# Stack loads one half step earlier, and the second layer's norms on GpSimd instead of VectorE

**Profile.** One profiled execution on the slowest core, in us unless ns is written; L12 is line 12 of the kernel. 1 busy time (PEld: TensorE's weight loads), 2 busy tenths in 40 slices (PEclk: granted clock), 3 DMA queues, 4 the chain that ended last, 5 costly groups with the idle time before them and its releaser, 6 DMA issues. The chain is left out here.

```text
span 877.8 us, 30099 instructions
## 1 busy us (share of the span) xinstructions
PE 780.0 (89%) x11511; PEld 724.0 (82%) x11511; DVE 687.1 (78%) x2385; ACT 596.3 (68%) x1298; POOL 580.6 (66%) x617
## 2 busy tenths in 40 slices
PE   3464689999999999999999989999999899888976
PEld 2343478999999998999999989999999898777875
DVE  3674778888787888888887868787888686798973
ACT  3365768878787877787787868787878673454442
POOL 4264646778778787879788868888878573222321
PEclk9855679999999999999999999999999999999999
DMA  6569999788878888789898978879798765110002
GB/s 229 164 139 207 244 199 227 139 151 140 163 141 151 154 146 153 145 151 148 154 154 153 157 129 143 159 152 150 139 157 135 129 109 146 49 50 26 25 2 97
DMA packets 319541, 122.99 MB, mean 140 GB/s; under 512 B 274717, under 2 KB 312613, under 8 KB 319397
## 3 DMA queue, kind: packets, MB, share of 16 engines
q1 hardware_dynamic: 318656, 120.53, 72.2%
q10 hardware_dynamic: 740, 0.54, 0.2%
HBM read 45.53 MB, written 8.39 MB: 61 GB/s over the span
## 5 line engine op out<-in xcount | busy, mean ns | idle before, releaser
L591 POOL TENSOR_TENSOR p_parts<-p,p_parts 128x512 f16<-128x512 f32 x256 | 296.6, 1159 | 134.0 <-ACT p_parts L706 118.3
L846 PE MATMUL psG<-xT,w_gu 128*128 128x128 f16 x3072 | 195.3, 221 | 6.6 <-DVE th_ga_h L1282 6.1
L583 POOL TENSOR_TENSOR hp_lo<-th_ga_h,hp_hi 128x512 f16<-128x512 f32 x136 | 157.6, 1159 | 57.9 <-ACT hp_hi L728 54.6
L846 PE MATMUL psU<-xT,w_gu 128*128 128x128 f16 x3072 | 192.5, 219 | 1.4 <-DVE th_ga_h L1290 1.3
L846 PEld LDWEIGHTS psG<-xT,w_gu 128*128 128x128 f16 x3072 | 178.2, 99 | 11.0 <-DVE th_ga_h L1282 9.0
L846 PE MATMUL psY<-w_dn,hp_hi 128*128 128x256 f16 x1024 | 182.5, 274 | 0.5 <-POOL hp_lo L583 0.5
L846 PEld LDWEIGHTS psU<-xT,w_gu 128*128 128x128 f16 x3072 | 175.8, 98 | 3.2 <-DVE th_ga_h L1290 2.6
L706 ACT ACTIVATE p_parts<-p 128x512 f16<-128x512 f32 x256 | 160.5, 627 | 6.9 <-DMA p_turn<-p_parts 6.2
L1206 DVE CUSTOM_DVE_ANT_0 ps<-ps,mask_in 128x256 f32<-128x256 f32 x256 | 104.2, 448 | 70.0 <-PE ps L846 69.4
L698 ACT ACTIVATE p<-ps,exp_bias 128x256 f32<-128x256 f32 x256 | 106.9, 469 | 64.9 <-DVE exp_bias L1210 63.9
L846 PE MATMUL psY<-w_dn,hp_lo 128*128 128x256 f16 x512 | 140.1, 274 | 0.0
(11 more groups left out here) (180 smaller groups left out, 1052.9 us busy)
## 6 DMA issues: line engine op xcount, KB each, us to landing
mask_in<-in_mask_Bx2048x_ff SPq DMA_DIRECT2D x32, 256.0 KB, 3.5
part_scratch<-parts SPq DMA_DIRECT2D x16, 384.0 KB, 4.1
q_stack<-part_scratch SPq DMA_DIRECT2D x62, 96.0 KB
k_stack<-part_scratch SPq DMA_DIRECT2D x62, 96.0 KB
stage<-in_L_ffn_gate_w SPq DMA_DIRECT2D x8, 512.0 KB, 5.1
stage<-in_L_ffn_up_w SPq DMA_DIRECT2D x8, 512.0 KB, 4.7
stage<-in_L_ffn_down_w SPq DMA_DIRECT2D x8, 512.0 KB, 4.4
p_turn<-p_parts SPq DMA_TRANSPOSE x256, 3.6
```

Of the source, the lines that this page charges most:

```text
L583: pool.tensor_tensor(hp_lo[:, u % 2, :], hb32[:, u % 2, :], hp_hi[:, u % 2, :], ALU.subtract).then_inc(s["h_split"], 1)
L591: pool.tensor_tensor(p_parts[:, g % 4, 1, :, :], p32[:, g % 2, :, :], p_parts[:, g % 4, 0, :, :], ALU.subtract).then_inc(s["plo_done"], 1)
L846: return pe.matmul(out_, lhsT, rhs, start=start, stop=stop, skip_group_check=shares_bank)
```

**Starting point.**

| what | value |
|---|---|
| time, median of 3 runs | 874.48 us (869.98 to 880.75) |
| time of the profiled execution | 879.49 us |
| its span | 877.8 us |
| PE busy | 780.0 us (89%) |
| DVE busy | 687.1 us (78%) |
| ACT busy | 596.3 us (68%) |
| POOL busy | 580.6 us (66%) |
| mean granted TensorE clock | 0.957 |

**Task.**

```python
x = x + tanh(g_xattn[0]) * L0_xattn(layernorm(x), ctx, ctx, mask, Wq, bq, Wk, bk, Wv, bv)  # 8 heads of 8, scores 256 x 256
x = x + tanh(g_ffn[0]) * L0_ffn(layernorm(x), router, gate, up, down)   # 8 experts of 512, top-p 0.9
x = x + tanh(g_xattn[1]) * L1_xattn(layernorm(x), ctx, valid)           # one head, D = 256
x = x + tanh(g_ffn[1]) * L1_ffn(layernorm(x), gate_up, down)            # 4 experts of 256
```

**Modification.** The four pieces of the next pair's stacks are issued at half steps 5, 7, 9 and 11 of the pair's sixteen instead of 6, 8, 10 and 12; the mask load moves from half step 1 to 0 of its step. In the second layer GpSimd, having made the power, makes the two norm instructions itself (in order ahead of its next hp_lo), and VectorE's are taken out; the semaphores between power and norm go.

```diff
--- before.py
+++ after.py
@@ -144,7 +144,7 @@
             gate_used up_used h_hi h_split down_done dve_step pool_step
             d0_loaded d1_loaded dw_hi dw_split xt3_done ctxT_done sc_done sc_masked
             c_exp pT_ready pT_done read_done xn4T xn4_hi xn4_split cx0_loaded cx1_loaded
-            d_yevac d_yT d_out xn3_ready xn4_ready xn3T cxT ln3_in ln4_in pow3_done pow4_done out0_stored out1_stored
+            d_yevac d_yT d_out xn3_ready xn4_ready xn3T cxT ln3_in ln4_in out0_stored out1_stored
             mask_m_loaded bd_ready""".split()
         s = {n: sem(n) for n in names}
 
@@ -436,7 +436,7 @@
                     g = 8 * n + i
                     if 1 <= g <= 8 * B:
                         turn(g - 1)
-                    if i == 1 and 1 <= n and n + 1 < B:
+                    if i == 0 and 1 <= n and n + 1 < B:
                         sp.wait_ge(s["max_done"], 16 * n)
                         load_mask(n + 1, (n + 1) % 2)
                     if even and i == 3 and 1 <= q and q + 1 < NPAIR:
@@ -445,11 +445,11 @@
                     if even and i == 2 and q + 3 < NPAIR:
                         sp.wait_ge(s["v_projected"], q + 2)
                         sp.dma_start(ctx_in[:, 1 - par, :], ctx_d[q + 3]).then_inc(s[f"ctx{1 - par}_loaded"], 16)
-                    if even and i == 6 and q + 1 < NPAIR:
+                    if even and i in (5, 7) and q + 1 < NPAIR:
                         sp.wait_ge(s["scores_done"], 8 * n)
-                        load_stacks(sp, 1 - par, q + 1, 0)
-                    if not even and i in (0, 2, 4) and q + 1 < NPAIR:
-                        load_stacks(sp, 1 - par, q + 1, 1 + i // 2)
+                        load_stacks(sp, 1 - par, q + 1, i // 2 - 2)
+                    if not even and i in (1, 3) and q + 1 < NPAIR:
+                        load_stacks(sp, 1 - par, q + 1, 2 + i // 2)
                     if i % 2 == 0 and 6 + g // 2 < 3 * NE:
                         load_weight_stage(6 + g // 2)
                     for t, r in late_at(n, i):
@@ -591,11 +591,15 @@
                 pool.tensor_tensor(p_parts[:, g % 4, 1, :, :], p32[:, g % 2, :, :], p_parts[:, g % 4, 0, :, :],
                                    ALU.subtract).then_inc(s["plo_done"], 1)
 
-            def late_pow(t, kind):
+            def late_norm(t, kind):
 
                 pool.wait_ge(s[f"ln{3 + kind}_in"], t + 1)
-                pool.tensor_tensor(crs[:, kind, :], cve[:, kind, :], minus_half[:, 0:2], ALU.pow
-                                   ).then_inc(s[f"pow{3 + kind}_done"], 1)
+                st.link(pool.tensor_tensor(crs[:, kind, :], cve[:, kind, :], minus_half[:, 0:2], ALU.pow))
+                if t:
+                    pool.wait_ge(s[f"xn{3 + kind}T"], t)
+                for u in range(2):
+                    pool.tensor_scalar((xn3, xn4)[kind][:, u, :], x_res[:, 2 * t + u, :], cmv[:, kind, u, 0:1],
+                                       crs[:, kind, u:u + 1], ALU.subtract, ALU.mult).then_inc(s[f"xn{3 + kind}_ready"], 1)
 
             def weigh_pv(n):
 
@@ -623,9 +627,9 @@
                         weigh_pv(n - 1)
                     for t, r in late_at(n, i):
                         if r == 4:
-                            late_pow(t, 1)
+                            late_norm(t, 1)
                         if r == -2:
-                            late_pow(t, 0)
+                            late_norm(t, 0)
                     if (n % 2, i) == (1, 7) and q + 2 < NPAIR:
                         cut_qk(q + 2, 0)
                     if n % 2 == 0 and n and i < 3 and q + 1 < NPAIR:
@@ -1341,14 +1345,6 @@
                     st.link(dve.bn_aggr(cmv[:, kind, u, :], cstat[:, kind, u, :]))
                 dve.tensor_scalar(cve[:, kind, :], cmv[:, kind, :, 1], EPS, None, ALU.add).then_inc(s[f"ln{3 + kind}_in"], 1)
 
-            def late_norm(t, kind):
-                dve.wait_ge(s[f"pow{3 + kind}_done"], t + 1)
-                if t:
-                    dve.wait_ge(s[f"xn{3 + kind}T"], t)
-                for u in range(2):
-                    dve.tensor_scalar((xn3, xn4)[kind][:, u, :], x_res[:, 2 * t + u, :], cmv[:, kind, u, 0:1],
-                                      crs[:, kind, u:u + 1], ALU.subtract, ALU.mult).then_inc(s[f"xn{3 + kind}_ready"], 1)
-
             def late_masks(t):
 
                 if t == 0:
@@ -1448,15 +1444,11 @@
                         if r == -2:
                             late_stats(t, 0)
                             late_masks(t)
-                        elif r == -1:
-                            late_norm(t, 0)
                         elif r == 2:
                             late_masked(t)
                         elif r == 4:
                             late_attend(t)
                             late_stats(t, 1)
-                        elif r == 5:
-                            late_norm(t, 1)
                         elif r == 7:
                             late_x_low(t)
                     e = late_cut_at(n, i)
```

**After the run.** About level: a run takes 0.36% less time than it did.

The changed kernel took 872.46 us (median of 20 runs, 869.63 to 877.66) against 876.15 us before (20 runs, 869.98 to 880.75). The ratio is 0.9964 with a 95% interval of 0.9949 to 0.9979: 3 to 4 us faster (2 to 4 by the interval), where 13 were forecast. The profiled execution took 872.53 us, with a span of 870.8 us; the one of before, 879.49 us, lies above its own median, so a comparison of the two traces shows some 3 us more gain than the medians do.

The account below looks back on a forecast made before the run. TensorE was taken to set the pace in the main stage, with VectorE fullest in the last. 874.5 - 9 (stack waits) - 4 (norms) = 861.5, said as 862 us; 8 times in 10 between 852 and 873.

Parts of the forecast that it names:

- what the two norms cost on GpSimd: Second layer: two norms of about 0.7 us each on GpSimd, ready near 810.1 us, as early as from VectorE.
- What the loads would bring: Main stage: pieces issued one half step earlier remove nearly all k_stack waits of TensorE, 9 of 12.2 us.
- the early pairs would gain little: Main stage, early pairs: pieces may land no sooner, so the waits left beyond the 9 of 12.2 us stay there.
- What the norms would bring: Last stage: VectorE gains about 1 us per 6 us period, TensorE 0.3 to 0.4 over some 15 norms, taken as 4 us.
- the last term (4 to 5 us): Last stage: TensorE, which idled 1.74 us for VectorE at 808.89, gains about 4 to 5 us from VectorE's freed time.
- hp_lo would come close: Last stage: hp_lo, behind the norms, ends near 811.3 instead of 809.78 us; down products needing it began at 811.69.
- The way to the other side: Norms 1.2 us each, hp_lo last, 24 us lost; stack loads bring only 4: 895 us. Slower by over 2%: 0.06.

**Why the prediction was wrong.**

The step that failed is what the two norms cost on GpSimd: the forecast gave them 0.7 us each and took the result to be ready as early as from VectorE. They took 1.22 us each, TensorE waited for them, and that ate most of what the stack loads had won.

**What the loads would bring: the mechanism was right, the term too small.** The forecast was that loads issued one half step earlier land before TensorE asks for them, for 9 us. All waits for k_stack went (12.2 us between 90 and 745 us before, none after). With the stack and mask loads moved alone the kernel took 859.9 us against 872.0, 12 us less (9 to 15 by the interval); without the mask's move it took 857.7 against 874.1. One more such wait lay ahead of the stretch that the forecast counted, and went too:

```profile
86.66 0.61 PE L846 MATMUL ps<-k_stack,q_stack 128*128 128x256 bf16 x2 [2.55 <-DMA k_stack<-part_scratch]
```

A missing term is the price of a long wait beyond its length. TensorE rows before the change, around the start of a pair's scores (start us, us, count):

```profile
511.43 1.50 PE L846 MATMUL psU<-xT,w_gu 128*128 128x128 f16 x24
515.18 0.60 PE L846 MATMUL ps<-k_stack,q_stack 128*128 128x256 bf16 x2 [2.25 <-DMA k_stack<-part_scratch]
...
517.12 2.12 PE L846 MATMUL psG<-xT,w_gu 128*128 128x128 f16 x24
```

and the stretch that they lie in:

```profile
515.00:520.00 5.00, 4.82 (x50) 4.21 (x51) 2.57 (x10) 1.56 (x4) 2.69 (x3) 0.66 0.91 164
```

Behind the wait of 2.25 us the granted clock was 0.66 in that stretch, that is, part of it at the lower level of 1.2 GHz, and 24 matmuls took 2.12 us instead of 1.50. The batch (from the 21st of GpSimd's weighings to the 22nd) took 529.63 - 504.99 = 24.64 us, where the same batch took 516.57 - 495.21 = 21.36 after the change: 3.3 us for a wait of 2.25. The same happened once more, near 685 us, behind a wait of 2.27 us, where the clock was 0.66 from 685 to 690; behind the shorter waits for k_stack (1.37 us and less) it stayed full between 200 and 700 us. The Trainium skill, on its page "TensorE: Matmul & The Clock Gate", Part 1, says that the array's clock follows its recent activity and has the two levels; the rows agree.

That the early pairs would gain little was wrong in the traces: GpSimd's weighing of the fourth batch began at 150.5 us before and at 145.5 after. In all six traces with the early loads moved it began between 143.6 and 147.6 us, in the two without at 150.1 and 150.5. The queue of SyncE shows where stack and weight loads had shared a half step. Before:

```profile
75.55 0.68 SPq L342 DMA_DIRECT2D q_stack<-part_scratch  x1
76.28 0.66 SPq L347 DMA_DIRECT2D k_stack<-part_scratch  x1
76.99 0.47 SPq L352 DMA_DIRECT2D q_stack<-part_scratch  x1
77.50 0.39 SPq L378 DMA_DIRECT2D stage<-in_L_ffn_down_w  x1
78.01 4.06 SPq L428 DMA_TRANSPOSE p_turn<-p_parts  x2
```

After the change the three stack loads stand between two transposes and the weight load between the next two. That this is why the early batches ran faster is not shown. With the new half steps for the first two pairs alone the time was 869.8 against 872.0 us, ratio 0.9952 to 1.0009, so this share isn't proved by the times.

**What the norms would bring: the wrong sign, and the main cause of the outcome.** The forecast's 0.7 us for a norm was an estimate from a subtraction of two tensors of twice the length (1.16 us); and from VectorE's freed time TensorE was to gain 4 us. (The forecast's own factors, 0.3 to 0.4 us over 15 norms, give 4.5 to 6.) The instruction took 1.22 us (GpSimd's norms, all 32, after; shortest, median and longest in ns):

```profile
L601 POOL TENSOR_SCALAR xn<-x_res,cmv,crs x32: 1216/1226/2802, 725.3 to 847.2; 128x256 f32<-128x256 f32 x32
```

On VectorE it had taken 0.41 us in the median and at most 1.24. An estimate by output size from another operation on the same engine missed by 1.7 times. Two in a row put 2.43 us or more between the power and TensorE's turn of the result, sixteen times. With the norms alone moved to GpSimd the kernel took 886.5 us against 872.0. In the changed kernel the time from GpSimd's last weighing of the first layer's attention to the end, which is the second layer, was 152.8 us instead of 139.5. That is where the gain of the loads went. In the two traces it is 20.3 us won and 13.3 given back. Some 3 to 4 of the 20.3 belong to the one trace of before: with only the norms moved, and so the same loads, the last weighing stood at 734.8 us and not at 738.3. In timed runs of each part alone it is 12 us won and 14 lost, and the whole change left 3.7 us between the medians of 20 runs each. The uncertainty of the parts (3 to 4 us each) only just allows this.

The account of the 13.3 us, from TensorE's waits in that stage: for the norms 16.3 instead of 5.1 us (+11.2), for hp_lo (the low part of an expert unit, GpSimd's next work) 6.4 instead of 1.4 (+5.0), for VectorE's gate and up products 1.6 instead of 8.8 (-7.2); together +9.0. The forecast had the last term (4 to 5 us) and said that hp_lo would come close; it had not seen the first. A slower clock takes most of the rest. The granted clock was 0.66 from 730 to 735 us, behind waits of 0.89 and 1.34 us less than 2 us apart, and 0.71 from 850 to 855, behind a wait of 2.64 us for a norm. By an estimate from these two stretches that is 5 x 0.34 + 5 x 0.29 = 3.2 us; before, no stretch of five microseconds between 700 and 870 us was under 0.99.

That the length of the two in a row is the cause, two runs show. With hp_lo made ahead of the norms, so that they came still later, the kernel took 880.5 us and TensorE waited 27.5 us for them. With one norm on GpSimd and the other on VectorE it took 863.3 us, TensorE waited 3.1 us for norms, and the second layer took 142.5 us.

**The way to the other side** that the forecast named had the norms at 1.2 us each on GpSimd, which is what they measured, and priced them at 24 us because hp_lo would be the last to arrive. The price was 13 in the traces, because VectorE's products came sooner in exchange, and it lay more in the wait for the norms than in that for hp_lo.

**What to carry to other kernels.**

The busy share says which engine is full, not whose duration stands in the chain. Before work is moved off a full engine, add up the chain that crosses it with the duration on the new engine: here the link of the two norms, between the power and TensorE's turn, went from 0.7 to 1.6 us on VectorE to 2.4 to 4.0 on GpSimd, and the freed engine waited for TensorE instead. Take that duration from a row of the same operation with the same kinds of operand, and when there is none, give the estimate a factor of two and let the range hold it. Where TensorE is otherwise full, a wait for a load is worth moving that load one step earlier, and a long wait costs more than its length when the clock falls behind it, as it did here behind those of 2.25 and 2.27 us.

**What the runs showed of the hardware.**

GpSimd took 1.22 us for a tensor_scalar of 128x256 f32 with two scalars from SBUF, but 0.70 us for a tensor_tensor of the same size, with both inputs in SBUF. VectorE took 0.41 us for the tensor_scalar when it ran freely. Where the two engines met, instructions of either took longer. Before the change VectorE's two norms, begun at 808.75 us beside an hp_lo subtraction of GpSimd that ran from 808.62 to 809.78, took 1.50 us. After, GpSimd's norms met VectorE's cut of the second layer's weights:

```profile
771.38 4.01 POOL L601 TENSOR_SCALAR xn<-x_res,cmv,crs 128x256 f32<-128x256 f32 x2
```

```profile
772.56 1.23 DVE L1335 SCALAR_TENSOR_TENSOR d_gu<-d_st,d_gu 128x1024 f16<-128x1024 f32 x1 [0.34 <-ACT d_dn L783]
```

A cut of 0.68 us followed it on VectorE. VectorE's cut took 1.23 us here and 1.22 to 1.23 before the change, so it was GpSimd that gave way. The two norms took 4.01 us instead of 2.43, in three of sixteen pairs of norms, and 3.47 in a fourth. The Trainium skill, on its page "Trainium Architecture — The Big Picture", section "What this means for kernel authors", says that the port pair which VectorE and GpSimd share is an exclusive lock; the stretched rows on either side agree with it. This contention is some 5.8 us of GpSimd's time (3 x 1.58 + 1.04), which is inside the 13.3 us and was not tried apart. Behind these four pairs TensorE waited 5.6 of its 16.3 us for norms (0.99, 1.53, 1.54 and 1.54), so up to that much may be owed to the meeting and not to GpSimd's own 1.22 us. With one norm on each engine none of GpSimd's took over 1.40 us, so that run took away both.
